# Position scores of a Perceiver block loaded for one tile at a time in place of two

**Trace summary.** The page is one execution under the profiler, slowest core; times in us unless marked ns, Lnnn a source line. Parts: engine busy times, 40 slices in busy tenths (PEclk is TensorE's granted clock), DMA queues, the critical chain, the costliest instruction groups (busy, mean ns, idle before and its releaser), DMA issues.

```text
span 443.6 us, 18930 instructions
## 1 busy us (share of the span) xinstructions
PE 416.6 (94%) x7182; PEld 327.3 (74%) x7182; DVE 356.0 (80%) x1493; ACT 229.6 (52%) x625; POOL 209.0 (47%) x400
## 2 busy tenths in 40 slices
PE   8989999999999999998779888898999999999996
PEld 8879999888888888886445555565577667766774
DVE  4797888887777778777666778887899999999994
ACT  2326666544454454444577767687344444444442
POOL 4345555444544453443466666876243343344331
PEclk9999999999999999999899999999999999999999
DMA  8794333365336577552255563300000000000000
GB/s 229 238 280 146 101 96 89 84 169 158 108 120 166 151 213 227 153 130 62 65 187 147 147 181 103 98 3 3 9 13 20 18 19 13 20 18 18 14 20 24
DMA packets 50697, 45.06 MB, mean 102 GB/s; under 512 B 3852, under 2 KB 42672, under 8 KB 50480
## 3 DMA queue, kind: packets, MB, share of 16 engines
q1 hardware_dynamic: 49920, 43.62, 34.3%
q10 hardware_dynamic: 688, 0.23, 0.2%
HBM read 31.16 MB, written 10.58 MB: 94 GB/s over the span
## 4 chain that ended last, share of the span: by engine, by line
PE 68%; DVE 13%; issue 9%; DMA 4%; POOL 3%; ACT 2%; DVEq 0%; SPq 0%; ACTq 0%; POOLq 0%
PE psum L951 6%; PE psum L952 6%; PE psum L1039 6%; PE psum L1092 5%; PE psum L1133 4%; PE psum L1111 4%; DVE arena L888 3%; PE psum L1152 3%; POOL arena L499 3%; PE psum L1012 3%; PE psum L1141 3%; PE psum L1021 3%; PE psum L1199 2%; PE psum L1069 2%; DMA arena<-in_ctx_main 2%
## 5 line engine op out<-in xcount | busy, mean ns | idle before, releaser
L441 POOL TENSOR_TENSOR arena<-arena,half 128x1 f32<-128x1 f32 x32 | 17.6, 549 | 88.1 <-DVE arena L745 88.1
L499 POOL TENSOR_TENSOR arena<-arena,half 128x1 f32<-128x1 f32 x32 | 17.6, 550 | 77.1 <-DVE arena L915 77.1
L951 PE MATMUL psum<-arena 128*128 128x129 f32 x256 | 49.7, 275 | 0.5 <-DMA arena<-in_ctx_main 0.5
L952 PE MATMUL psum<-arena 128*128 128x129 f32 x256 | 49.5, 274 | 0.0
L791 DVE SCALAR_TENSOR_TENSOR arena<-row_sb,arena,psum 128x128 f32<-128x128 f32 x128 | 35.9, 343 | 14.0 <-PE psum L1039 13.8
L526 ACT ACTIVATE pos_st<-psum 128x512 f32<-128x512 f32 x32 | 19.1, 597 | 51.5 <-PE psum L1092 51.4
L493 POOL TENSOR_TENSOR arena<-arena 128x512 f32<-128x512 f32 x32 | 33.5, 1048 | 23.3 <-POOL v_blk L328 12.1
L1199 PE MATMUL psum<-w_sb,arena 128*128 128x128 f32 x320 | 41.2, 275 | 2.0 <-ACT arena L608 1.7
L1199 PEld LDWEIGHTS psum<-w_sb,arena 128*128 128x128 f32 x320 | 38.3, 191 | 3.9 <-ACT arena L608 2.2
L951 PEld LDWEIGHTS psum<-arena 128*128 128x128 f32 x256 | 40.3, 197 | 0.7 <-DMA arena<-in_ctx_main 0.7
L952 PEld LDWEIGHTS psum<-arena 128*128 128x128 f32 x256 | 38.7, 191 | 0.0
(11 more groups left out here) (152 smaller groups left out, 1183.3 us busy)
## 6 DMA issues: line engine op xcount, KB each, us to landing
arena<-in_ctx_main SPq DMA_DIRECT2D x31, 512.0 KB, 4.7
pos_scratch<-pos_st SPq DMA_DIRECT2D x32, 256.0 KB, 3.0
pos_sb<-pos_scratch SPq DMA_DIRECT2D x64, 128.0 KB, 2.9
k_blk<-k_all SPq DMA_DIRECT2D x64, 32.0 KB
out_x<-x_all SPq DMA_DIRECT2D x32, 64.0 KB, 1.5
pos_sb<-in_mask SPq DMA_DIRECT2D x1, 1028.0 KB, 8.9
w_sb<-in_weights SPq DMA_DIRECT2D x1, 964.0 KB, 6.8
arena<-piece_scratch SPq DMA_DIRECT2D x60, 9.1 KB
```

The costliest lines, as they stand in the source:

```text
L499: pool.tensor_tensor(rs3[:, slot:slot + 1], ve3[:, slot:slot + 1], half[:], ALU.pow).then_inc(rs3_done, 1)
L951: mm(o, c_sb[:, slot, b, 0, 0:D], c_sb[:, slot, b, 0, :], start=n == 0, stop=False)
L952: mm(o, c_sb[:, slot, b, 1, 0:D], c_sb[:, slot, b, 1, :], start=False, stop=False)
```

**Timings so far.**

| | before |
|---|---|
| time, median of 3 runs (lowest to highest) | 446.08 us (445.13 to 448.28) |
| the profiled execution's own time | 445.43 us |
| span of the profiled execution | 443.6 us |
| TensorE busy | 416.6 us (94%) |
| VectorE busy | 356.0 us (80%) |
| ScalarE busy | 229.6 us (52%) |
| GpSimd busy | 209.0 us (47%) |
| mean granted clock of TensorE | 0.996 |
| position loads (line 409) | 64 of 128 KB, 2.9 us from issue to landing |
| position stores (line 401) | 32 of 256 KB, 3.0 us |
| context loads (line 341) | 31 of 512 KB, 4.7 us |
| key copies (line 396) | 64 of 32 KB |

**Reference program.**

```python
content_score = jnp.einsum('bthd,bshd->bhts', q + u_bias, k)
pos_score = jnp.einsum('bthd,phd->bhtp', q + v_bias, p)
pos_score = _rel_shift(pos_score)
score = (content_score + pos_score) / math.sqrt(dh)
attn = jax.nn.softmax(score, axis=-1)
```

**Modification.** The unit of the position loads goes from two tiles to one: eight buffers of one tile, each with a semaphore of its own, in place of four buffers of two tiles. Each load of a unit is four requests, one for each sequence of the tile; a request has 32 rows, which were 4 KB and are now 2 KB. A buffer is filled again after one addition in place of two. The first group's loads go from steps 24 to 27 to steps 24 to 31; the next ones, which were issued at every second step from 36 to 46 (six units), are issued at every step from 36 to 45 (ten units), and the rest follows after the loop. VectorE now waits for a load at each tile.

```diff
-UT = 2
+UT = 1
 UNITS = TILES // UT
 UPG = KT // UT
 KB = GROUPS - 1
+LATE_UNIT = UPG + 10
...
-                for u in range(UPG, 2 * UPG + 2):
+                for u in range(UPG, LATE_UNIT):
                     if is_step(i, MERGE + 3 + UT * (u - UPG)):
                         sp.wait_ge(sc_done, UT * (u - UPG + 1))
                         load_positions(u)
...
-            for u in range(2 * UPG + 2, UNITS):
+            for u in range(LATE_UNIT, UNITS):
                 sp.wait_ge(sc_done, UT * (u - UPG + 1))
                 load_positions(u)
```

**Forecast.** TensorE was taken to carry the chain, with the position loads off it. The sum was 446.08 us plus 0 to 0.8 us of added cost, giving 446.4 us, range 444.6 to 449.4.

**Effect.** Run time went down by 0.58%.

The changed kernel took 444.01 us (median of 16 runs, 442.04 to 448.86) against 447.35 us for the kernel before in the same set (16 runs, 444.04 to 450.58): a ratio of 0.9942, 95% interval 0.9915 to 0.9969. In a second set, measured beside the last experiment, it took 445.30 us against 446.53 us, a ratio of 0.9964 (0.9924 to 1.0004). So it is about 0.5% faster, some 2 us.

What follows compares the result with a forecast made beforehand.

Steps and rivals of the forecast that it cites:

- The step that failed: VectorE's score additions never wait for position loads, so splitting the loads gains nothing unless their lateness becomes a wait.
- The cost of 64 more requests and 16 more waits: SyncE's queue: 0.42 to 0.8 us per request; VectorE: under 0.05 us per wait, under 0.8 us for the waits.
- The cross stage: Position loads move from four steps to eight, a step lasting 6.35 us; context loads stay as late as before, not later.
- The tight place: Attention stage: tile 18's load starts at about 262 us, lands near 266.7, just before its scores at 267.02.
- The feared wait for loads: Attention stage: sets issue in 3.6 us, tiles 14 to 17 4 us later, TensorE waits 3 us; about 451 us.

Runs made afterwards that it cites:

- the last experiment: Against the kernel before: only later loads changed, to 64 KB requests into eight buffers, two tiles after every second addition; 445.20 us against 446.53 us, ratio 0.9970.
- the four-tile kernel: Against the kernel before: position loads for four tiles at a time, 256 KB requests with 8 KB rows, two buffers; 456.75 us against 446.59 us, ratio 1.0238.

**Why the prediction was wrong.**

The prediction was no change, 446.4 us in a range of 444.6 to 449.4, by a sum of 446.08 + 0 to 0.8 us. The kernel got about 0.5% faster: 444.01 against 447.35 us (ratio 0.9942, 0.9915 to 0.9969) and 445.30 against 446.53 us (0.9964, 0.9924 to 1.0004).

**The step that failed** is "So the loads lie off the path, and splitting them pays only if their lateness becomes a wait." That nobody waits for the loads' data was right, before and after. But TensorE, which carries the chain, gets its own instructions by DMA too, in 16 KB packets of 256 instructions, which the profile counts against the same 16 DMA engines. In the self-attention it issues so many small matmuls that it runs dry: it stops at positions that lie multiples of 256 instructions apart and goes on 1.3 to 1.5 us after such a packet has landed. The profile before showed this as idle time that nothing released, 8.5 us between 215 and 300 us of the span, and the changed kernel's shows 6.5 us. So the loads did lie on the path, through TensorE's instructions and not through their own data; the prediction never asked what that idle time was.

**The main cause** of the gain is that the later position loads, in smaller requests, take less of that time from TensorE. ("Later" are the loads of the second to fourth group of eight tiles, which run during the self-attention.) In single profiles its idle time without a releaser in this stretch is 3.8 us with no later loads, 5.1 to 6.5 us in three kernels whose later loads are 64 KB requests, 6.7 to 8.5 us in three with 128 KB, and 11.1 us with 256 KB; a fourth kernel with 64 KB, which made TensorE wait elsewhere, had 2.6 us. In time: without the later loads the ratio is 0.9957 (0.9922 to 0.9991), so that their mere traffic cost about 0.4%; with the later loads alone in 64 KB requests it is 0.9973 (0.9943 to 1.0003), and with the same requests still issued two tiles at a time 0.9970 (0.9938 to 1.0001). So what matters is the size of the request, or the lower rate of bytes that came with it, and not the refill after every addition. Changing the first group's loads alone gave 1.0011 (0.9981 to 1.0041).

Times go with the mean granted clock of each execution, so the kernels can also be set side by side at equal clock: one straight line per kernel, with a common slope, through the executions that the ratios use, of all but the four-tile kernel (slope 2.0 us per 0.01 of clock). At a clock of 0.992 that gives 445.3 to 445.9 us for three sets of the kernel before, 445.7 for the first group alone, 444.5 for the later loads alone, 444.6 for them in pairs, 444.0 and 443.8 for the whole change, 442.6 without later loads, with standard errors of 0.25 to 0.4 us. It says the same of these kernels. Half bursts (the four 128 KB requests of a two-tile load issued two at a time) come to 444.8 us by it, which cannot be told from the later loads alone in 64 KB requests, and 64 KB requests throughout, eight to a two-tile load, to 447.9 us.

**The cost of 64 more requests and 16 more waits**, put at up to 0.8 us, did not show: no addition waited for a load, and the stretch from the first to the last addition shrank from 84.3 to 82.6 us. A smaller cost inside that gain is not excluded.

**The cross stage.** The prediction said that the context loads would stay as late as before. Some came earlier (one at 165.00 us where it had been 167.26, since four requests of 64 KB ahead of it were issued in 1.81 us and four of 128 KB in 3.63), and one came later (190.90 us for 189.88), where positions now go too. That this is worth nothing agrees with the 1.0011 of the first group's loads alone.

**The tight place** was there but wider than thought. Tile 18's load was put at about 262 us; it was issued at 259.25, because three of the four sets of requests ahead of it took 1.7 to 1.9 us and not 2.6. The feared wait for loads appeared only when every two-tile load, the first group's too, was made of eight small requests with one wait for all: then additions waited 3.6 us for loads and TensorE 0.8 us for a context load in the profile, and the kernel took 1.0059 (1.0027 to 1.0092) of before.

**What stays open.** Nothing separates the request's 64 KB from its rows of 2 KB, both halved at once, nor the size from the rate: between 250 and 285 us the DMA engines moved 145 GB/s in the kernel before and with the first group's loads alone changed, 138 with half bursts, 118 to 122 in the three kernels with later loads of 64 KB above, 158 with 256 KB and 24 without later loads, and the idle time follows this rate as well as it follows the size. Half bursts with requests of 128 KB measured 0.9994 (0.9956 to 1.0032), which excludes little. How the packets delay one another was not seen directly: from TensorE passing one of those positions between 215 and 300 us to the landing of the next 16 KB packet took 2.4 us on average without later loads, 2.8 to 2.9 us in those three kernels, 3.0 us in the kernel before, 2.9 us with the first group's loads alone changed and 3.4 us with 256 KB, but 2.5 us with half bursts. With 256 KB, TensorE's clock was at its lower level for 27 us as well, so its 2.4% are not the cost of the loads alone. The Trainium skill, "DMA: Bandwidth & Descriptors", section "Queues, rings and completion order", says that a DMA engine takes turns between its queues a whole packet at a time, which would fit smaller packets helping, if its packets are those that the profile counts; no run here shows the order within an engine.

**What to carry to other kernels.**

Idle time of the engine that sets the pace which nothing released is a question, not noise: where it returns at equal distances in the instruction stream, look whether it ends each time a fixed while after a packet of an instruction queue, as here. Then the engine is waiting for its instructions, and bulk transfers beside them can cost time though nobody waits for their data. Smaller requests gave some of that back here, but each cost the issuing queue 0.4 to 0.6 us as a rule, and the same small requests, eight to a two-tile load with one wait for all of them, made the kernel 0.6% slower. Gains of half a per cent in a kernel whose executions spread by over 1% need several sets of runs, and a single profile can be of an untypical execution.

**What the runs showed of the hardware.**

TensorE's 14,954 recorded instructions came in 58 packets of 16 KB, and its supply ran dry in the stage with about 150 small instructions per tile and 2.7 us per tile (84.3 us for 31 tiles); without the later position loads 3.8 us of such idle time remained. Executions of one kernel differ, in part with the granted clock: 25 runs of the kernel before in one set spread from 443.94 to 449.40 us, and 0.01 of mean clock went with 2.0 us. In the kernel with four-tile loads TensorE was granted half clock (1.2 GHz) from 212.9 to 240.2 us of the span, after an idle time of 1.7 us between the two stages that every profile here has; in the kernel before the half clock that began at the same place lasted 3.4 us.
